# Two-layer graph network, one core: node tables A and B made in groups of four blocks, A ahead of B, first gathers issued in the table stage, edge tables and weights loaded later

## The edit

The table stage works in groups of four blocks (512 nodes; 13 groups, the last of two blocks). x is split into a high and a low part (fp32r) and so is Wm1; each product is three fp32r matmuls. Product A of group g comes first, product B of group g - 7 after it. bm1 is added to A instead of B. Chunks are laid out so that a partition holds neighbouring rows. When all of A is stored, GpSimd issues the 16 gathers of the first four tiles inside the table stage. Fewer tables are loaded there: the other weights are loaded at the start of the message stage, and the tables of segment ends, `pen` and the weight parts move to the norm stage.

```diff
-            C, IN = 5, NB // 10
+            Q = 4
+            NG = -(-NB // Q)
+            LAG = 7
+            RX, RA, RB, RH = 4, 3, 4, LAG + 2
+            def chunk(t, g):
+                return t[Q * P * g:Q * P * g + size(g) * P, :].rearrange("(p c) f -> p c f", c=size(g))
 # gpsimd, table stage
-                for out, in_ in weights:
-                    pool.dma_start(out, in_).then_inc(s_w, 16)
                 pool.memset(agg[:, :], 0.0)
-                ... (waits for masks, stores keep_t, pen_t, rel_t)
-                pool.wait_ge(s_w, 16 * len(weights))
+                pool.wait_ge(s_ia, U)
+                for r in range(RA):
+                    pool.wait_ge(s_ast[r], uses(NG, RA, r))
+                pool.sem_inc(s_turn, 1)
+                for s in range(U):
+                    for j in range(G):
+                        pool.indirect_dma_start(ga[:, s, j, :], None, a_t, bass.IndirectOffsetOnAxis(
+                            ap=ia[:, s, j:j + 1], axis=0)).then_inc(s_g[s], 16)
 # sync, table stage
+                for g in range(NG):
+                    nxt = g + RX
+                    if nxt < NG:
+                        sp.wait_ge(s_xt_ps, g + 1)
+                        sp.dma_start(xb[:, nxt % RX, 0:size(nxt), :], chunk(d["x"], nxt)).then_inc(s_x[nxt % RX], 16)
+                    sp.wait_ge(s_a, g + 1)
+                    sp.dma_start(chunk(a_t, g), a_s[:, g % RA, 0:size(g), :]).then_inc(s_ast[g % RA], 16)
+                    if g >= LAG:
+                        store_b(g - LAG)
+                for g in range(NG - LAG, NG):
+                    store_b(g)
+                    if g == NG - LAG:
+                        sp.wait_ge(s_rel, 2)
+                        sp.dma_start(rel_t.rearrange("(p c) -> p c", c=2 * T), rel[:, :]).then_inc(s_mask_st, 16)
 # tensor, table stage: one product of one group
-                        pe.matmul(bank[2 + s % 2][:, 0:H], xt[:, s % 2, :], wm1[:, 0:H], start=True, stop=True)
-                        pe.matmul(bank[4 + s % 2][:, 0:H], xt[:, s % 2, :], wm1[:, H:2 * H], start=True, stop=True).then_inc(s_ab_ps, 1)
+                    for c in range(size(g)):
+                        pe.matmul(out, x_hi[:, r, at], wm1_hi[:, w], start=(c % 2 == 0), stop=False)
+                        pe.matmul(out, x_hi[:, r, at], wm1_lo[:, w], start=False, stop=False)
+                        last = pe.matmul(out, x_lo[:, r, at], wm1_hi[:, w], start=False, stop=end)
 # vector, table stage
+                for g in range(NG):
+                    biased(g)                    # a_s <- psum + bm1, 128x1024
+                    if g >= LAG:
+                        b_low(g - LAG)           # low part of B, 128x1024
+                    if g + 2 < NG:
+                        low(g + 2)               # x_lo, 128x512
+                    if g == 3:
+                        dve.wait_ge(s_edges, 7 * 16)
+                        for s in range(U):
+                            dve.tensor_copy(ia[:, s, :], src[:, G * s:G * s + G]).then_inc(s_ia, 1)
 # gpsimd, message stage: tiles 0 to 3 are gone
-                    over(pool, body, IT)
+                    with pool.Fori(1, IT - 1) as i:
+                        body(i)
+                    body(IT - 1)
 # sync, message stage
                 def short():
                     ...
-                    for out, in_ in (rows_i, rows_n (4 parts), w_f, ww_b, bm_c):
-                        sp.dma_start(out, in_).then_inc(s_ends, 16)
+                    later_weights()              # wm3 wn1 wn2 w1 wd_s ww w2 bm3 bn2 bm b2 bn1 b1 bm_c
 # vector, message stage
-                            if isinstance(t, int) and t == 0:
-                                segment_ends()
-                            if isinstance(t, int) and t == 1:
-                                segment_ranks()
 # tensor, message stage
-                            if isinstance(t, int) and t == 1:
-                                pe.wait_ge(s_ended, 1)
-                                ... (seven transposes of ended)
-                                pe.wait_ge(s_rank, 3)
 # norm stage
+                    if k == 4:                   # sync
+                        edge_loads()             # cur_i prev_i w_f ww_b rows_i rows_n (4 parts) first_i
+                    if k == 30:                  # sync
+                        edge_stores()            # pen_t, w3_t (3 parts)
+                    if k == 24 or k == 30:       # tensor: four, then three transposes of ended
+                    if k == 12:                  # vector; then one or a few operations at each of
+                        dve.wait_ge(s_edges, 10 * 16)      # k = 13 to 22, 26 and 32
+                        dve.tensor_tensor(same[:, :], cur_i[:, :], prev_i[:, :], ALU.is_equal).then_inc(s_conv, 1)
+                    if k == 21:
+                        dve.tensor_tensor(ended[:, :, :], rows_i[:, :, :], rows_n[:, :, :], ALU.not_equal).then_inc(s_ended, 1)
```

More of the change, by code:

```diff
@@ L160, in program @@
         s_turn, s_aggr = sem("pool_turn"), sem("dve_aggr")
+        s_w = sem("weights")
+        s_g = [sem(f"l0_gather{s}") for s in range(U)]
         psum = ctx.enter_context(nc.psum_tensor("psum", [P, 8, 512], F32))
@@ L187, in program @@
[L187 to L190, removed]
-            block = sx.enter_context(nc.Block())
-            def past(i, s, ahead):
-                return isinstance(i, int) and i * 2 * C + s + ahead >= NB
+            wm1_hi, wm1_lo = tmp("wm1_hi", [P, 2 * H], F32R), tmp("wm1_lo", [P, 2 * H], F32R)
@@ new lines, in program @@
+            xb = tmp("xb", [P, RX, Q, D])
+            x_hi, x_lo = tmp("x_hi", [P, RH, Q * P], F32R), tmp("x_lo", [P, RH, Q * P], F32R)
+            a_s, bb_s = tmp("a_s", [P, RA, Q, H]), tmp("bb_s", [P, RB, Q, 2, H], F32R)
+            s_diag, s_edges, s_wm1, s_wm1_hl, s_bm1, s_ia = (sem("p_" + x) for x in "diag edges wm1 wm1_hl bm1 ia".split())
+            s_rel, s_mask_st, s_span = (sem("p_" + x) for x in "rel mask_st span".split())
+            s_x = [sem(f"n0_x{r}") for r in range(RX)]
+            s_ast = [sem(f"n0_ast{r}") for r in range(RA)]
@@ new lines, in program, with size @@
+            s_bst = [sem(f"n0_bst{r}") for r in range(RB)]
+            s_xt_ps, s_xh, s_xl, s_a_ps, s_b_ps, s_a, s_bh, s_bl = (sem("n0_" + x) for x in "xt_ps xh xl a_ps b_ps a bh bl".split())
+            ab = [psum[:, 2 + 2 * i:4 + 2 * i, :] for i in range(3)]
+            block = sx.enter_context(nc.Block())
+            def size(g):
+                return min(Q, NB - g * Q)
+            def chunk(t, g):
+                return t[Q * P * g:Q * P * g + size(g) * P, :].rearrange("(p c) f -> p c f", c=size(g))
@@ L196, in _, with place, uses @@
+            def place(part, g):
+                if part == 0:
+                    return g + max(0, g - LAG)
+                return 2 * g + LAG + 1 if g + LAG < NG else NG + g
+            product_at = {place(part, g): (part, g) for part in range(2) for g in range(NG)}
+            def uses(count, ring, r):
+                return 16 * len(range(r, count, ring))
             @block.gpsimd
@@ L201, in _ @@
                                    pattern=[[-1, 2 * P]], channel_multiplier=1).then_inc(s_diag, 1)
[L202 to L205, removed]
+                pool.iota(node_i[:, :], pattern=[[P, NB]], base=0, channel_multiplier=1).then_inc(s_diag, 1)
+                for out, in_ in (
+                    (src[:, :], d["src"]),
                     (two_i[:, :], d["dst_cur"].rearrange("(p c) -> p c", c=2 * T)),
@@ L208, in _ @@
                     (tile_last[:, :], d["tile_last"]),
-                    (last_i[:, :], d["dst_last"].partition_broadcast(P)),
-                ]
-                for out, in_ in loads:
+                    (wm2[:, :, :], d["L0_gnn_Wm2"].rearrange("(a p) n -> p a n", p=P)),
+                    (bm2[:, :], d["L0_gnn_bm2"]),
+                    (dst[:, :], d["dst"]),
+                ):
                     pool.dma_start(out, in_).then_inc(s_edges, 16)
-                weights = [(t[:, :, :], d[name].rearrange("(a p) n -> p a n", p=P)) for name, t in (
-                    ("L0_gnn_Wm2", wm2), ("L0_gnn_Wm3", wm3), ("L0_gnn_Wn1", wn1), ("L0_gnn_Wn2", wn2),
-                    ("L1_gnn_W1", w1))]
@@ L246, in body @@
[L246 to L261, removed]
+                for g in range(RX):
+                    sp.dma_start(xb[:, g, 0:size(g), :], chunk(d["x"], g)).then_inc(s_x[g], 16)
+                    if g == 0:
+                        sp.dma_start(bm1[:, :], d["L0_gnn_bm1"].partition_broadcast(P)).then_inc(s_bm1, 16)
+                for g in range(NG):
[7 more added lines that the diff above has]
+                        store_b(g - LAG)
@@ L263, in _ @@
+                for g in range(NG - LAG, NG):
[3 more added lines that the diff above has]
+                        sp.dma_start(rel_t.rearrange("(p c) -> p c", c=2 * T), rel[:, :]).then_inc(s_mask_st, 16)
+                sp.wait_ge(s_mask_st, 16)
```

(185 more changed lines are left out.)

305 lines of the change are left out of this document (137 added, 168 removed).

## What the kernel has to compute

```python
def layer0(x):                       # message network, mean over incoming edges
    msg_in = concatenate([x[src], x[dst]])            # 100000 x 256
    h = relu(msg_in @ Wm1 + bm1)                      # 256 wide
    h = relu(h @ Wm2 + bm2)
    messages = h @ Wm3 + bm3                          # 128 wide
    agg = segment_sum(messages, dst) / clip(count, 1)
    return x + relu([x, agg] @ Wn1 + bn1) @ Wn2 + bn2
x = layernorm(x + layer0(x))
def layer1(z):                       # linear message, max over incoming edges
    msgs = z[dst] @ Wd + z[src] @ Ws + edge_weight * ww + bm
    agg = segment_max(msgs, dst)
    return relu(z @ W1a + agg @ W1b + b1) @ W2 + b2
x = layernorm(x + layer1(x))
```

## Where the time went without the edit

| what | value |
|---|---|
| profiled execution, its own time | 2277.55 us |
| span of its profile | 2275.7 us |
| busy PE / DVE / ACT / POOL | 2073.9 / 1541.4 / 1076.8 / 1537.1 us |
| table stage | 0 to about 88 us |
| message stage | about 88 to 1120 us |
| norm stage | about 1120 to 1260 us |
| layer 1 | the rest |
| `a_t` stores / `bb_t` stores / `x` loads in the table stage | 10 of 640 KB / 10 of 1280 KB / 10 of 320 KB |
| steady tile of the message stage: first A transpose of one tile and of the next | 499.84 and 504.96 us |
| gather of A (GpSimd, 784 of them) | 972 ns busy, 0.30 us between two |

### Profiler output for the unedited kernel

One profiled execution on the slowest core, in us unless ns is written; L12 is line 12 of the kernel. 1 busy time (PEld: TensorE's weight loads), 2 busy tenths in 40 slices (PEclk: granted clock), 3 DMA queues, 4 the chain that ended last, 5 costly groups with the idle time before them and its releaser, 6 DMA issues. The chain is left out here.

```text
span 2275.7 us, 51659 instructions
## 1 busy us (share of the span) xinstructions
PE 2073.9 (91%) x13420; PEld 1905.7 (84%) x13420; DVE 1541.4 (68%) x3315; ACT 1076.8 (47%) x2754; POOL 1537.1 (68%) x1604
## 2 busy tenths in 40 slices
PE   7599999999999999999899689878888987987987
PEld 5499999999999999999899578767777876876776
DVE  5589989898989989898766445445454444455444
ACT  4378787888778787888676111111111111111111
POOL 4367777777777777777200577777777777777774
PEclk8799999999999999999999555565566556556555
DMA  9845555555555555555322333323333333333331
GB/s 297 284 131 154 153 153 153 154 152 155 153 153 155 154 154 153 154 153 155 89 76 78 77 81 82 84 83 82 81 84 82 83 84 82 81 84 82 83 84 48
DMA packets 204429, 276.52 MB, mean 122 GB/s; under 512 B 42717, under 2 KB 158335, under 8 KB 204373
## 3 DMA queue, kind: packets, MB, share of 16 engines
q0 software_dynamic: 64160, 158.63, 25.2%
q1 hardware_dynamic: 140212, 117.23, 18.0%
HBM read 247.73 MB, written 27.96 MB: 121 GB/s over the span
## 5 line engine op out<-in xcount | busy, mean ns | idle before, releaser
L1285 POOL DMA_INDIRECT gp<-p_t,ia x784 | 747.0, 953 | 402.1 <-issue 211.3
L485 POOL DMA_INDIRECT ga<-a_t,ia x784 | 762.4, 972 | 251.5 <-issue 241.9
L1480 ACT COPY rowed<-psum 128x512 f32<-128x512 f32 x196 | 114.9, 586 | 860.9 <-PE psum L1392 860.9
L657 PE MATMUL psum<-wm_hi,h_hi 128*128 128x256 f32 x1568 | 456.1, 291 | 1.7 <-DVE end_at L943 1.2
L658 PE MATMUL psum<-wm_lo,h_hi 128*128 128x256 f32 x1568 | 438.3, 279 | 0.0
L659 PE MATMUL psum<-wm_hi,h_lo 128*128 128x256 f32 x1568 | 438.2, 279 | 0.0
L1529 DVE TENSOR_TENSOR_SCAN sc<-pen,sc,psum 128x512 f32<-128x512 bf16 x196 | 250.8, 1279 | 216.0 <-PE psum L1383 212.0
L1401 PEld LDWEIGHTS psum<-pick,rowed 128*128 128x128 f32 x1568 | 334.3, 313 | 0.9 <-DVE pick L1537 0.7
L1401 PE MATMUL psum<-pick,rowed 128*128 128x64 f32 x1568 | 332.7, 388 | 0.3 <-issue 0.3
L1383 PE MATMUL psum<-diag,gp 128*128 128x128 f32 x784 | 201.4, 406 | 133.6 <-DMA gp<-p_t,ia 133.3
L1383 PEld LDWEIGHTS psum<-diag,gp 128*128 128x128 f32 x784 | 129.0, 202 | 218.5 <-DMA gp<-p_t,ia 201.6
(11 more groups left out here) (181 smaller groups left out, 3191.9 us busy)
## 6 DMA issues: line engine op xcount, KB each, us to landing
rel<-rel_t SPq DMA_DIRECT2D x196, 128.0 KB
win<-bb_t SPq DMA_DIRECT2D x392, 64.0 KB
pen<-pen_t SPq DMA_DIRECT2D x196, 128.0 KB, 3.0
bb_t<-bb_s SPq DMA_DIRECT2D x10, 1280.0 KB, 6.8
ga<-a_t,ia POOLq DMA_INDIRECT x784
gp<-p_t,ia POOLq DMA_INDIRECT x784
a_t<-a_s SPq DMA_DIRECT2D x10, 640.0 KB, 5.2
xb<-in_x SPq DMA_DIRECT2D x10, 320.0 KB, 7.1
```

What stands on the lines that cost most here:

```text
L485: pool.indirect_dma_start(ga[:, s, j, :], None, a_t, bass.IndirectOffsetOnAxis(ap=ia[:, s, j:j + 1], axis=0)).then_inc(s_g[s], 16)
L657: pe.matmul(out, h1_hi[:, q, k, here], wm2_hi[:, k, :], start=(jj == 0 and k == 0), stop=False)
L1285: pool.indirect_dma_start(gp[:, s, j, :], None, p_t, bass.IndirectOffsetOnAxis(ap=ia[:, s, j:j + 1], axis=0)).then_inc(s_g[s], 16)
```

## Timing with the edit

Run time stayed within half a per cent, down by 0.18%.

The changed kernel takes 2272.91 us (median of 20 runs, 2266.45 to 2275.09), the kernel before 2276.68 us (median of 20 runs beside them, 2273.36 to 2279.81): a ratio of 0.9982, 95% interval 0.9975 to 0.9988. It is faster by 3.8 us, or 0.17%, where 23 us were forecast; the forecast gave a change within 0.2% a chance of 0.03. The profiled execution took 2272.61 us, with a span of 2270.8 us, 4.9 us less than before.

The account below looks back on a forecast made before the run. The prediction took the table stage to be bound by its DMAs and the norm stage by a full TensorE. Its terms, 12 + 15 - 4 = 23 us gained, gave 2254.5 us, range 2244 to 2265.

Parts of the forecast that it names:

- the first two terms: Table stage ends near 76 us instead of 88, 12 us gained; message stage start, 15 us gained.
- with gathers landed and tables gone, only the first rel and window loads and the first layer's latency remain: Message stage start: third tile's window product comes about 13 us after the stage starts, not 28; 15 us gained.
- The steady pace stays: Message stage: TensorE keeps 5.12 us a tile; GpSimd's four gathers of about 1.27 us stay just below it.
- loads ahead of the x loads in the same queue: Norm stage: about 3 MB of loads there and seven transposes should cost 4 us; added VectorE operations mostly fit.
- The prediction's own way to a slower kernel: Table stage end stays at 88 us, weight loads delay the message stage, norm stage stalls 6 us: 2283 us; slower 0.03.
- the wait for the 14 weight loads: Message stage start, in the slower case: the start waits on these loads instead; no size of its own given.
- the bytes stay near 27 MB: Table stage: some 3 MB of index, weight and mask traffic dropped, about 2 MB brought back by 16 early gathers.
- 370 GB/s from the start: Table stage: even flow with larger pieces, where the first 30 us reached 271 GB/s; 73 us plus some 3 us latency.
- no change forecast: Layer 1: the prediction called it unchanged and gave it no term in the sum.

## Looking back

### Why the prediction was wrong

The forecast was 2254.5 us, range 2244 to 2265, from three terms: 12 us gained in the table stage, 15 us at the start of the message stage, 4 us lost in the norm stage. Measured were 2272.91 us against 2276.68 before. **The main cause of the missing gain is three side effects of the change, each shown by an edit that takes it away: a small load placed late on SyncE (9.0 us), ten loads issued in one piece in the norm stage (8.5 us) and shifted addresses of operands in the message stage (4.3 us).** With all three mended the kernel took 2251.78 us. A fourth part, 6 us of the table stage's 12, was not mended by any edit: its DMA rate over the whole stage was 339 GB/s, not 370.

That 2251.78 us lies near the forecast is partly luck. In that kernel the third tile's window product came 18.8 us earlier than before the change, where the first two terms promise 27. What made up for it was not in the sum: 3.9 us between the third and the fifth tile, 1.1 us gained in the norm stage instead of 4 lost, and 2.3 us in layer 1.

- **Start of the message stage: 15 us forecast, 5.1 us measured, up to the third tile's window product (the first product of a tile, which brings in its rows of B).** The prediction said that "with gathers landed and tables gone, only the first rel and window loads and the first layer's latency remain". This step failed. One table was not gone: VectorE still makes tables from `first_i`, the first node of each tile, before the first tile's low part, and the change moved that load behind the loads of four tiles. VectorE waited 7.95 us for it, and the stage took 22.9 us to that product. With the load put first the product came at 96.3 us instead of 105.3, 14.1 us into the stage where 13 were forecast, and the kernel took 2262.94 us. The chain of waits behind the moved load was not followed. A further 3.8 us, not forecast, came between the third and fifth tiles. The prediction took the kernel before to run at 5.12 us a tile from the third tile on; but there the fourth tile's window product came 9.3 us behind the third's (125.60 against 116.28), and after the change it was 5.5 us.
- **"The steady pace stays": it did not, and that cost 4.5 us.** A tile took 5.143 us instead of 5.120, over 191 tiles. The change altered the sizes of buffers that lie ahead of those of the message stage, which moved these by 5504 bytes a partition. An unused buffer that moves them back restored 5.119 us and the kernel took 2267.23 us. The slower part is the second layer: without the longer first gap, its matmuls of 256 columns start 118.5 ns apart, 117 before the change, both at the full granted clock. Which of the buffers matters was not tried.
- **Norm stage: 4 us lost forecast, 7.4 us measured.** The mechanism was right, "loads ahead of the x loads in the same queue", and the size was off. TensorE stopped for 5.7 us and then ran at a granted clock of 0.58 for 5.6 us. With the same loads spread over six steps the stage took 140.8 us, less than the 141.9 us of the kernel before and 8.5 us less than the 149.3 of the kernel as changed, and the kernel took 2262.29 us. So the added operations of VectorE and the seven transposes cost nothing that shows. SyncE needed 7.3 us to issue the ten loads; the x load behind them was issued at 1126.7 us and released TensorE at 1130.5, 3.8 us later, where the median x load lands 1.9 us after its issue. The Trainium skill, page "DMA: Bandwidth & Descriptors", section "Queues, rings and completion order", states that each DMA engine consumes the descriptors of a ring in ring order; the late landing of that x load agrees with it. The prediction's own way to a slower kernel held this stall, at 6 us; the wait for the 14 weight loads that it also held did not come, as moving the one small load ended the wait with the weight loads left where they were.
- **Table stage: 12 us forecast, 5.8 us measured.** That the bytes stay near 27 MB was right (the stretches up to 80 us add up to 27.1 MB). The mis-sized term is the rate, 370 GB/s from the start: it was 385 to 409 GB/s from 20 to 70 us but 211 GB/s in the first 20, a mean of 339 over 80 us. The second group of x arrived only at 10.9 us. The 2 MB of the 16 early gathers were in the forecast's 27 MB. With these gathers put back behind the stage it ended at 76.4 us, where the forecast had it, but with 25.1 MB moved; the kernel then took 2265.75 us. What slowed the first 20 us was read from the trace, not tried.
- **Layer 1: no change forecast, 2.9 us gained between its first and last gather.** The seven kernels with the change, as it was and mended, took 980.9 to 982.8 us there, the one trace of before 984.8. No run isolates the cause; the change also gives that stage's buffers other addresses.

### What to carry to other kernels

When work is taken off the start of a stage, list what the first tile still needs and at what place in the issuing engine's order each load now stands: here a load of 98 KB behind twelve others cost 9 us. Spread bulk loads between the loads that feed a running pipeline instead of issuing them in one piece. When buffers are added or resized, compare the steady pace of untouched stages before and after; here a half per cent of pace over 1000 us cost 4.5 us, and the whole measured gain was 3.8 us.

### What the runs showed that was not expected

- The address of operands alone changed TensorE's pace: 5.143 to 5.144 us a tile with the buffers 5504 bytes lower, 5.119 to 5.123 at the old place, in eight kernels without exception (four of each kind). In the kernels before and after the change the granted clock of that stretch is 1.00.
- A stop of 5.7 us in TensorE cost 8.5 us: in the 5.6 us after it the granted clock was 0.58, for the most part the level of 1.2 GHz. The wait for the late small load shows the same: 7.6 us of waiting cost 9.0 us, as the 24 matmuls behind it took 4.40 us instead of 2.95.
- Gathers issued as soon as their table is stored did not pay: 16 of them among the last stores lengthened the stage by 6 us, and with the three side effects mended no difference shows between the kernel with them (2251.78 us) and without (2251.91 us).
